# Routing of a mixture of experts: stationary gate weights on four column tiles, slot lists with the lines moving, owners listed between two quarters

**Profiler page.** The page is one execution under the profiler, slowest core; times in us unless marked ns, Lnnn a source line. Parts: engine busy times, 40 slices in busy tenths (PEclk is TensorE's granted clock), DMA queues, the critical chain, the costliest instruction groups (busy, mean ns, idle before and its releaser), DMA issues. The chain is left out here.

```text
span 2921.2 us, 57310 instructions
## 1 busy us (share of the span) xinstructions
PE 2626.6 (90%) x19192; PEld 2094.9 (72%) x19192; DVE 1530.3 (52%) x3355; ACT 1120.2 (38%) x2382; POOL 599.5 (21%) x650
## 2 busy tenths in 40 slices
PE   7999989799999975999999799899799999669992
PEld 4555555488888865888888566566688888668881
DVE  6777746466676644000000288454577777443335
ACT  3333336355555530333333344222455555202220
POOL 0000000023333300222222100000233333015542
PEclk9999989899999965999999899899899999669996
DMA  5111158787777712555555698000688887116567
GB/s 148 44 25 29 29 172 287 252 201 192 189 188 187 187 51 72 189 189 189 189 189 185 192 343 306 16 1 1 159 205 205 205 203 188 51 61 213 200 209 208
DMA packets 288416, 463.54 MB, mean 159 GB/s; under 512 B 75074, under 2 KB 216228, under 8 KB 288276
## 3 DMA queue, kind: packets, MB, share of 16 engines
q1 hardware_dynamic: 271508, 412.45, 49.6%
q0 software_dynamic: 16768, 49.30, 5.1%
HBM read 342.60 MB, written 119.02 MB: 158 GB/s over the span
## 5 line engine op out<-in xcount | busy, mean ns | idle before, releaser
L1444 ACT ACTIVATE x_probT<-banks 125x448 f32<-125x448 f32 x768 | 418.0, 544 | 382.5 <-PE banks L1341 372.1
L1544 DVE TENSOR_REDUCE x_neg_max<-banks 112x2 f32<-112x750 f32 x512 | 455.5, 931 | 93.0 <-PE banks L1325 93.0
L2066 PE MATMUL banks<-f_xT,f_w 128*128 128x256 f32 (+1 forms) x1680 | 367.4, 375 | 22.2 <-DMA f_b<-in_L_ffn_b 9.3
L2066 PEld LDWEIGHTS banks<-f_xT,f_w 128*128 128x128 f32 x1680 | 307.7, 194 | 75.7 <-issue 11.2
L1490 POOL TENSOR_TENSOR x_diag<-ident,x_neg_max 112x448 fp32r<-112x448 f32 x256 | 240.9, 941 | 580.7 <-DVE x_neg_max L1544 553.3
L2078 PE MATMUL banks<-f_w,f_hT 128*128 128x256 f32 x1584 | 353.5, 379 | 0.0
L1339 PE MATMUL banks<-x_diag,x_ones 112*125 112x448 f32 x768 | 323.4, 421 | 0.7 <-ACT x_probT L1444 0.6
L2078 PEld LDWEIGHTS banks<-f_w,f_hT 128*128 128x128 f32 x1584 | 295.5, 190 | 37.3
L1341 PEld LDWEIGHTS banks<-x_qP,x_kP 128*125 128x125 f32 x1536 | 289.5, 189 | 15.0
L1341 PE MATMUL banks<-x_qP,x_kP 128*125 128x224 f32 x1536 | 290.0, 270 | 0.0
L2125 DVE TENSOR_TENSOR f_y<-banks,f_b 128x256 f32<-128x256 f32 x66 | 25.2, 420 | 475.7 <-PE banks L2078 475.7
(11 more groups left out here) (324 smaller groups left out, 3911.7 us busy)
## 6 DMA issues: line engine op xcount, KB each, us to landing
x_kP<-k_halves SPq DMA_DIRECT2D x512, 188.0 KB, 3.6
f_w<-in_L_ffn_w SPq DMA_DIRECT2D x70, 1024.0 KB
f_w<-in_L_ffn_w SPq DMA_DIRECT2D x70, 512.0 KB
x_qP<-q_halves SPq DMA_DIRECT2D x512, 56.0 KB, 3.3
x_v<-v_rows SPq DMA_DIRECT2D x64, 408.0 KB, 3.2
k_halves<-p_halves SPq DMA_DIRECT2D x32, 752.0 KB, 4.5
k_halves<-f_d_halves SPq DMA_DIRECT2D x32, 752.0 KB, 6.5
q_halves<-x_q_halves SPq DMA_DIRECT2D x64, 224.0 KB, 2.3
```

The costliest lines, as they stand in the source:

```text
L1444: act.activation(probT[:, u % 2, c].rearrange("k h t -> k (h t)"), ST[i % 2][0:KB, 0:HU * T], ACT.Exp).then_inc(exp_done, 1)
L1544: dve.tensor_reduce(mx[:, u % RING, 2 * pair:2 * pair + 2], psum[0:T, 2 * pair:2 * pair + 2, 0:NKV], AX_X, ALU.max, negate=True).then_inc( ...
L2066: last = pe.matmul(bank[1 + f % 3][:, 0:width], w1[:, r, k, f * P:(f + 1) * P], xT[:, r, k, 0:width], start=(k == 0), stop=(k == KD - 1))
```

**Starting point.**

| what | before |
|---|---|
| median of three runs (lowest to highest) | 2928.42 us (2922.52 to 2928.68) |
| profiled execution: its time, its span | 2923.38 us, 2921.2 us |
| TensorE busy over the span | 90% |
| granted TensorE clock, mean over the span | 0.929 of full |
| granted clock in the two slices (73 us each) of layer 0's routing | 0.6 and 0.5 |
| granted clock in the two slices of layer 1's routing | 0.6 and 0.6 |
| layer 0: first operation of the routing, last logits read, slot sums read | 1048.64, 1086.28, 1144.94 us |
| layer 1: first operation of the routing, last logits read, slot sums read | 2499.09, 2539.77, 2598.44 us |
| VectorE's three operations for one quarter of the slot factors | 2.29, 1.26 and 1.26 us |
| VectorE's waits for TensorE before quarters 3 and 4, and before the read | 2.29, 1.95 and 8.78 us |

**Task.**

```python
logits = jnp.einsum('btd,ed->bte', x, router_w)       # 8 experts
top_vals, top_idx = jax.lax.top_k(logits, K)          # K = 2
top_w = jax.nn.softmax(top_vals, axis=-1)
...
h = jnp.square(jax.nn.relu(jnp.einsum('nd,edh->enh', xf, w1)))
y = jnp.einsum('enh,ehd->end', h, w2)
y_sel = y[idx_f, jnp.arange(N)[:, None]]
out = jnp.einsum('nk,nkd->nd', w_f, y_sel)
```

**Patch.** It touches the routing stage alone, in both layers. The gate's eight columns are widened with zeros to 32 and become the stationary operand; each of the four sequences of a group has a column tile of its own, and the logits come out transposed (32 lines for each sequence). ScalarE copies them to SBUF, TensorE turns them back one group later, and VectorE reads them then. In the slot products the two factors change places, so that the sum comes out as 66 x 128; it is copied to SBUF and turned once at the end. The operations that list the owners keep their form and move from ahead of the slot numbers to between quarters 2 and 3 of the slot factors.

```diff
-            gw = tmp("gate_w", [P, KD, E])
+            gw = tmp("gate_w", [P, KD, P // GROUP])
+            logitT = tmp("logitT", [P, 2, T])
...
+                    made(pool.memset(gw[:, :, E:P // GROUP], 0.0))
...
                         pe.wait_ge(xT_ready, ONE + (g + 1) * KD)
                         if g >= 2:
+                            pe.wait_ge(logit_taken, ONE + g - 1)
+                        for k in range(KD):
+                            for s in range(GROUP):
+                                last = pe.matmul(bank[4 + g % 2][s * GW:(s + 1) * GW, 0:T], gw[:, k, :],
+                                                 xTg[:, g % 2, k, s * T:(s + 1) * T],
+                                                 start=(k == 0), stop=(k == KD - 1))
+                        last.then_inc(logit_ps, 1)
+
+                    def turn_back(g):
+
+                        pe.wait_ge(logit_taken, ONE + g + 1)
+                        if g >= 2:
                             pe.wait_ge(logit_read, ONE + g - 1)
-                        for s in range(GROUP):
-                            for k in range(KD):
-                                last = pe.matmul(bank[4 + g % 2][0:T, s * E:(s + 1) * E],
-                                                 xTg[:, g % 2, k, s * T:(s + 1) * T],
-                                                 gw[:, k, :], start=(k == 0), stop=(k == KD - 1))
-                        last.then_inc(logit_ps, 1)
+                        pe.transpose(bank[6 + g % 2][0:T, 0:P], logitT[:, g % 2, :], ident[:]).then_inc(back_ps, 1)
 
                     turn_in(0)
                     for g in range(NG):
                         if g + 1 < NG:
                             turn_in(g + 1)
                         gate(g)
+                        if g > 0:
+                            turn_back(g - 1)
+                    turn_back(NG - 1)
...
-                        last = pe.matmul(bank[0][:, 0:NQ], is_line[:, part % 2, m, :], is_column[:, part % 2, m, :],
+                        last = pe.matmul(bank[0][0:NQ, 0:P], is_column[:, part % 2, m, :], is_line[:, part % 2, m, :],
                                          start=(n == 0), stop=(n == 2 * B - 1))
                         if m == per - 1:
                             last.then_inc(slots_ps, 1)
+                    pe.wait_ge(slots_kept, 1)
+                    pe.transpose(bank[3][:, 0:NQ], slots[:], ident[0:NQ, 0:NQ]).then_inc(slots_turned, 1)
...
+                    def take_logits(g):
+                        act.wait_ge(logit_ps, ONE + g + 1)
+                        if g >= 2:
+                            act.wait_ge(back_ps, ONE + g - 1)
+                        act.activation(logitT[:, g % 2, :], bank[4 + g % 2][:, 0:T], ACT.Copy).then_inc(logit_taken, 1)
...
+                        if g > 0:
+                            take_logits(g - 1)
+                    take_logits(NG - 1)
...
-                        dve.wait_ge(logit_ps, ONE + g + 1)
+                        dve.wait_ge(back_ps, ONE + g + 1)
                         lg = logit[:, g * GROUP:(g + 1) * GROUP, :]
-                        ps = bank[4 + g % 2][0:T, 0:GROUP * E].rearrange("t (s n) -> t s n", n=E)
+                        ps = bank[6 + g % 2][0:T, 0:P].rearrange("t (s n) -> t s n", n=GW)[:, :, 0:E]
...
                         if g + 2 < NG:
                             normed(g + 2)
-                        read_logits(g)
+                        if g > 0:
+                            read_logits(g - 1)
+                    read_logits(NG - 1)
...
-                    rows_at = own1[:, 2, :]
-                    ...
-                    link(dve.tensor_copy(owner[:], own1[:, 0, :]))
-                    dve.sem_inc(owned, 1)
+                    def list_owners():
+                        ...
...
                         dve.sem_inc(spread, 1)
+                        if n == 1:
+                            list_owners()
 
                     dve.wait_ge(slots_ps, PARTS)
-                    link(dve.tensor_scalar(lower[:], bank[0][:, 0:NQ], B * T + 0.5, -float(B * T), ALU.is_gt,
+                    dve.tensor_copy(slots[:], bank[0][0:NQ, 0:P]).then_inc(slots_kept, 1)
+                    dve.wait_ge(slots_turned, 1)
+                    link(dve.tensor_scalar(lower[:], bank[3][:, 0:NQ], B * T + 0.5, -float(B * T), ALU.is_gt,
                                            ALU.mult))
```

More of the change, by code:

```diff
@@ L1642, in experts @@
         logit_ps, logit_read = count("logit_ps"), count("logit_read")
+        logit_taken, back_ps = count("logit_taken"), count("back_ps")
+        GW = P // GROUP
+        slots_kept, slots_turned = flag("slots_kept"), flag("slots_turned")
         const_made, exp_asked, exp_done = flag("const_made"), flag("exp_asked"), flag("exp_done")
@@ L1693, in experts @@
             steps = tmp("steps", [T, E, STEPS])
-            tiles = tmp("tiles", [T, 2, E])
+            tiles = tmp("tiles", [T, 3, E])
             tend = tmp("tend", [T, 2, 2, E])
@@ L1706, in experts @@
             lower = tmp("lower", [P, NQ])
+            slots = tmp("slots", [NQ, P])
             spare_i, spare = tmp("spare_i", [P, NQ], mybir.dt.int32), tmp("spare", [P, NQ])
@@ L1716, in _ @@
                     with nc.allow_non_contiguous_dma(reason="eight columns of the gate"):
-                        sp.dma_start(gw[:], gate.rearrange("(k p) n -> p k n", p=P)).then_inc(gate_loads, 16)
+                        sp.dma_start(gw[:, :, 0:E], gate.rearrange("(k p) n -> p k n", p=P)).then_inc(gate_loads, 16)
                     if with_bias:
@@ L1750, in _ @@
                     pe.wait_ge(gate_loads, 16 * gate_dmas)
+                    pe.wait_ge(const_made, 8)
                     def turn_in(g):
@@ L1895, in _ @@
                     link(dve.tensor_scalar(single, single, float(SLOTS), None, ALU.mult))
-                    link(dve.tensor_copy(tend[:, 0], tiles[:]))
+                    link(dve.tensor_copy(tend[:, 0], tiles[:, 0:2]))
                     to, step = 0, 1
@@ L1920, in _ @@
[L1920 to L1923, removed]
+                    def list_owners():
+                        rows_at = own1[:, 2, :]
+                        link(dve.tensor_scalar(rows_at, iota[0:1, 0:NT], float(SLOTS), None, ALU.mult))
+                        for m in range(2):
+                            link(dve.tensor_tensor(own[:, m], wide(rows_at.unsqueeze(2), 2, E),
+                                                   wide(tend[0:1, to, m, :].unsqueeze(1), 1, NT), ALU.is_ge))
+                        link(dve.tensor_reduce(own1[:, 0:2, :], own[:], AX_X, ALU.add))
+                        link(dve.tensor_scalar(own1[:, 2, :], own1[:, 0, :], float(E), -float(E), ALU.is_ge, ALU.mult))
+                        link(dve.tensor_tensor(own1[:, 0, :], own1[:, 0, :], own1[:, 1, :], ALU.add))
+                        link(dve.tensor_tensor(own1[:, 0, :], own1[:, 0, :], own1[:, 2, :], ALU.add))
+                        link(dve.tensor_scalar(own1[:, 0, :], own1[:, 0, :], float(E - 1), None, ALU.min))
+                        link(dve.tensor_copy(owner[:], own1[:, 0, :]))
+                        dve.sem_inc(owned, 1)
@@ L1924, in _ @@
+                    far_at = tiles[:, 2, :]
+                    link(dve.tensor_tensor(far_at, send, single, ALU.subtract))
+                    link(dve.tensor_scalar(jump[:], far_at, 0.5, 0.5 * PAIRED * SLOTS, ALU.mult, ALU.add))
+                    link(dve.tensor_tensor(far_at, far_at, jump[:], ALU.min))
+                    link(dve.tensor_tensor(jump[:], far_at, pend, ALU.subtract))
                     link(dve.tensor_tensor(single, pend, pairs, ALU.subtract))
@@ L1952, in _ @@
                         dve.sem_inc(spread, 1)
+                        if n == 1:
+                            list_owners()
                     dve.wait_ge(slots_ps, PARTS)
-                    link(dve.tensor_scalar(lower[:], bank[0][:, 0:NQ], B * T + 0.5, -float(B * T), ALU.is_gt,
+                    dve.tensor_copy(slots[:], bank[0][0:NQ, 0:P]).then_inc(slots_kept, 1)
+                    dve.wait_ge(slots_turned, 1)
+                    link(dve.tensor_scalar(lower[:], bank[3][:, 0:NQ], B * T + 0.5, -float(B * T), ALU.is_gt,
                                            ALU.mult))
-                    link(dve.tensor_tensor(lower[:], lower[:], bank[0][:, 0:NQ], ALU.add))
+                    link(dve.tensor_tensor(lower[:], lower[:], bank[3][:, 0:NQ], ALU.add))
                     link(dve.tensor_copy(came[:], lower[:]))
                     dve.sem_inc(listed, 1)
-                    link(dve.scalar_tensor_tensor(out=spare[:], in0=bank[0][:, 0:NQ], scalar=0.5, in1=spare[:],
+                    link(dve.scalar_tensor_tensor(out=spare[:], in0=bank[3][:, 0:NQ], scalar=0.5, in1=spare[:],
                                                   op0=ALU.is_lt, op1=ALU.mult))
-                    link(dve.tensor_tensor(spare[:], spare[:], bank[0][:, 0:NQ], ALU.add))
```

(1 more changed line is left out.)

**Effect.** Faster: a run takes 1.7% less time than it did.

| | before | after |
|---|---|---|
| median (lowest to highest), 4 runs each | 2925.47 us (2921.24 to 2928.68) | 2874.15 us (2870.65 to 2878.89) |
| profiled execution: time, span | 2923.38, 2921.2 us | 2876.75, 2874.9 us |
| granted TensorE clock, mean over the span | 0.929 | 0.946 |

The ratio after to before is 0.9826, 95% interval 0.9813 to 0.9839: 51 us, or 1.7%, faster. The forecast was 37 us.

What follows compares the result with a forecast made beforehand. TensorE at its lower clock was taken to set the routings' pace. Per layer, gate 14 + owners 3 + slots 2.5 - end 0.9 made about 18.5 us, twice that 37: 2892 us, 8 in 10 between 2876 and 2908.

Steps and rivals of the forecast that it cites:

- The gate's group: Gate in both routings, at TensorE's lower clock: a group falls from about 4.4 to 2.5 us, some 14 us a layer.
- Column tiles side by side: Gate passes on four column tiles: 22 ns each in the cross-attention, so sixteen take 0.72 us at half that clock.
- The slot products: Slot products: 128 moving columns cost what 128 loaded did; 50% that the clock rises, then 5 us a layer go.
- The owners: Owners' list moved between two quarters, where VectorE idles over 2 us: 3.07 us leave the chain, 3 a layer.
- The end of the stage and the weights: End of slot stage: eviction and transpose add 0.9 us a layer; weights, still asked for 10 us before the gather, lose nothing.
- The other side: Both routings: column tiles don't overlap, gate pays 2 us, slot loads add 7 us a layer: 2942 us; slower given 0.03.

**Why the prediction was wrong.**

The direction was right and the time too cautious: 37 us were forecast, 51 came, and the measured 2874.15 us lies 2 us below the range of 2876 to 2908. The step that failed is the assumption that TensorE stays at its lower clock in the new gate. The main cause of the outcome is the gate stage, 17.5 and 20.2 us shorter in the two layers. With the eight expert columns (widened to 32) loaded and the rows moving, TensorE had a granted clock of 1.00 and 0.94 from the first gate group on in the two layers, where before it had 0.87 for 4.6 us and then 0.50 in the one, and 0.50 throughout in the other. The changed gate alone made the kernel 38 us faster, and zeros added to the moving operand of the old gate, which raised the clock without any column tile, made it 26 us faster.

- **The gate's group, the step that failed.** It was said that both routings go at the lower clock, and the new group was priced there, at 2.5 us, for 14 us a layer. It took 1.67 us, at the full clock. That the clock is at stake here, too, was readable from the trace of before: TensorE was busy without a gap (25.24 of 25.30 us) while it had 0.50, so what held the clock down was no idleness that the profile shows. With nothing changed but the gate's moving operand, widened from 8 to 112 columns by zeros, the clock was 0.93 in the gate stage, a group took 2.34 us instead of 4.4, and the kernel was 26 us faster. The prediction asked this question of the slot products and not of the gate, where it is the same question.
- **Column tiles side by side.** It was said that they would keep the cross-attention's pace, 22 ns a pass, and take 0.72 us for sixteen at half that clock. They kept the 22 ns, at the full clock: 0.35 us for sixteen loads. On top of the clock they gave 6.6 and 5.6 us a layer.
- **The slot products.** It was said that 128 moving columns cost as much as 128 loaded ones at the lower clock, and that the clock would rise with a chance of one half, worth 5 us a layer. A pass did take 0.20 us at first (0.21 before), and the clock did rise after 5 us. The swap alone brought 7.2 us a layer, with copy and turn already paid, and 15 us in the kernel. The 5 us were thus too low, and weighing them by a half left 2.5 us in the sum.
- **The owners.** It was said that the list's 3.07 us leave the chain because VectorE idles between the quarters. VectorE idled there because TensorE was at its lower clock: with the slot products swapped alone, its two waits fell from 2.29 and 1.95 us to 1.19 and none. So this term and the one on the slots' clock largely exclude each other, and the sum took both. With the list put back ahead of the slot numbers the kernel took 2876.10 us, the same within the scatter of the runs. With the list between the quarters TensorE waited 3.6 us there and came back at half clock for 4.8 us.
- **The end of the stage and the weights.** Copy and transpose were put at 0.9 us; from the copy's start to the read it is 0.66. The weights asked for later cost nothing, as was said: they were asked for 16 us ahead of the gather, and the first expert product followed the slot sums after 11.57 us, 11.45 before.
- **The other side.** That the column tiles would not overlap and that loads would add to the moving columns, for 2942 us, did not come about: the loads kept 22 ns a pass, and a slot pass took 0.20 us. Its price for the added loads was too low besides: 7 us a layer were named, but 66 columns more on each of 128 passes, at the 0.214 us that 128 columns took, come to 14 us.

In sum: 3.5 and 6.2 us a layer are missing in the gate's term (3.1 of the 6.2 because the second layer of the kernel before began its gate at the lower clock, in the profiled execution), and about 2.5 in what the slots and owners bring together (7.2 and 7.0 us a layer instead of 4.6).

In the slot products of the changed kernel, after 19.5 us without a weight load, TensorE began at a granted clock of 0.53 and had 1.00 from 5 us on. This agrees with the Trainium skill, "TensorE: Matmul & The Clock Gate", section "What's actually happening", which says that "the default state is throttled, and activity releases the throttle". A full row in the profile went with either clock here: 25.24 busy us of 25.30 with 0.50 in the gate of before, 18.55 of 18.60 with 0.93 when its moving operand was widened.

**What to carry to other kernels.**

Where TensorE's row is full and its granted clock is half, look at the shape of the passes. Here, passes that loaded more columns than they moved (112 and 8, 128 and 66) were at 0.50; making the larger operand the moving one, or in the gate even widening the moving one with zeros, brought the full clock, and no pass took longer for it. Price a stage at the clock that the new shape will get, and ask this of every stage that the change touches. And before work is put into another engine's wait, ask whether the same change removes that wait: VectorE's idle time between two quarters was free only as long as TensorE was the slower one.

**What the runs showed of the hardware.**

- The clock rose with columns of zeros too: with the gate's moving operand widened to 112 columns, 104 of them zeros, it was 0.93 in the gate stage, against 0.87 and then 0.50 with 8 columns.
- In these shapes, without column tiles, a pass took the time of the longer of its two sides: 0.21 us at the lower clock with 128 columns loaded and 66 moving, 0.20 with 66 loaded and 128 moving; for the gate with 112 columns loaded, sixteen passes at or near the full clock took about the same with 8 moving columns (loads 1.77 us) and with 112 (1.65 us).
- A wait of 3.6 us between the quarters of the slot products was followed by half clock (0.50 for the next 4.8 us); with the owners' list put back, waits of 1.5 and 1.3 us left it at 1.00.
